# Stage borders, first group norm, z projection and expert tiles of a three-stage fp32 kernel

### Which function is being tuned?

```python
# x: (16, 64, 32, 32) fp32: 16 images of 1024 tokens with 64 channels
x = cross_attention(x)                     # group norm, q/k/v, softmax over 1024 keys, 4 heads, x + h
t = to_tokens(x)                           # (16, 1024, 64)
t = t + mamba_fwd(_ln_t(t)) + mamba_bwd(_ln_t(t))
t = t + ffn(_ln_t(t))

def _ln_t(v, eps=1e-05):
    m = jnp.mean(v, axis=-1, keepdims=True)
    s = jnp.var(v, axis=-1, keepdims=True)
    return (v - m) / jnp.sqrt(s + eps)

def _mamba3(x, in_proj, ...):
    z, xbc, dt = jnp.split(x @ in_proj, ...)
    ...                                    # causal convolution of 4 taps on xbc, scan over 1024 tokens
    yg = y.reshape(b, l, D_INNER) * jax.nn.silu(z)
    return rms_norm(yg) * norm_w @ out_proj

def ffn(x):                                # 8 experts, top 2
    router_probs = jax.nn.softmax(x @ router_w + router_b, axis=-1)
    top_p, top_i = jax.lax.top_k(router_probs, K)
    top_p = top_p / jnp.sum(top_p, axis=-1, keepdims=True)
    expert_out = jnp.einsum('bnd,edc->bnec', x, expert_w) + expert_b
    gathered = jnp.take_along_axis(expert_out, top_i[..., None], axis=2)
    return jnp.einsum('bnk,bnkc->bnc', top_p, gathered)
```

### What was edited?

The preparation of the Mamba weights and the layer norm of pair 0 move from the head of the Mamba block into the last attention pair (`LN_IN`, `SET_IN` and others number the sections). The layer norms of the first two expert pairs move from the head of the expert block into Mamba units 28 to 31. The preparation of the expert constants moves from VectorE to GpSimd. The group norm's root of pairs 1 to 7 moves from GpSimd (`pow`) to ScalarE (`Ln`, `Exp`), its scale from section 17 to 19, and each pair's mean follows its statistics. The z projection reads its second half of the tokens from the shifted copy in the lower 64 rows. The transposes of the last Mamba unit come later. In the expert stage centring is done in four 64x64 tiles that put the second half of the tokens in the other image's rows; the experts' products put them back, and the swap by DMA goes.

```diff
-                            root(1, GN_REST)                 # GpSimd
+                        if not prev and sec == GN_ROOT_IN:   # ScalarE
+                            act.wait_ge(s_var, 2)
+                            act.activation(gn_log[:, GN_REST], var[:, GN_REST], ACT.Ln).then_inc(s_gnlog, 1)
+                            act.wait_ge(s_gnlog, 1)
+                            act.activation(rstd[:, GN_REST], gn_log[:, GN_REST], ACT.Exp, scale=-0.5).then_inc(s_rstd, 1)
-GN_SCALE_IN = 17
+GN_ROOT_IN, GN_SCALE_IN = 17, 19
+LN_IN = {24: ("mean", 0), 25: ("mean", 1), 27: ("var", 0), 28: ("var", 1)}
+LN_SQUARE_IN, LN_RSTD_IN, LN_TAPS_IN = (25, 26), 29, 30
+SET_IN = (17, 18, 19, 20, 21, 22, 23, 24, 25)
...
+                        if not more and made is not None and made[0] == "mean":
+                            ln_centre(made[1], at, made)
+                        if not more and sec in SET_IN:
+                            set_up(SET_IN.index(sec))
+                        if not more and sec == LN_TAPS_IN:
+                            ln_taps()
...
+def norm_in(w):
+    if w % UNITS_M == 1 and w // UNITS_M + 1 < PAIRS:
+        return w // UNITS_M + 1
+    return {ALL_UNITS - 4: PAIRS, ALL_UNITS - 2: PAIRS + 1}.get(w)
...
                     for h in range(2):
-                        pe.matmul(take(("z", v, h))[:, :], w_z[:, d, :], src(0, h * HALF, HALF),
+                        rows, start = slice(h * C, (h + 1) * C), PAD + h * (1 + HALF)
+                        pe.matmul(take(("z", v, h))[:, :], w_z[rows, d, :], taps[rows, img, start:start + HALF],
                                   start=True, stop=True).then_inc(s_full, 1)
...
-                ln_mean(0)
-                ln_var(0)
                 pe.wait_ge(s_set, N_SET)
                 project(0)
...
-                    transpose_scaled_c(w)
+                    if ahead:
+                        transpose_scaled_c(w)
                     ...
                     own_tokens(w, 0)
+                    if not ahead:
+                        transpose_scaled_c(w)
...
+                def expert_tokens(pair):
+                    dve.wait_ge(s_rstd, pair * 2)
+                    dve.tensor_tensor(k.tokens[:, pair - PAIRS, 0:HALF], xc[:, 0:HALF], ln_buf[:, 0:HALF], ALU.mult).then_inc(s_etok, 1)
+                    for img in range(2):
+                        rows, other = slice(img * C, (img + 1) * C), slice((1 - img) * C, (2 - img) * C)
+                        dve.tensor_tensor(k.tokens[other, pair - PAIRS, HALF:N], xc[rows, HALF:N], ln_buf[rows, HALF:N],
+                                          ALU.mult).then_inc(s_etok, 1)
...
                 def centred(p):
                     for h in range(2):
-                        mm = pe.matmul(route_ps[:, h, :], centre[:, :], k.X[:, p, half_cols(h)], start=True, stop=True)
+                        for img in range(2):
+                            mm = pe.matmul(route_ps[rows(img if h == 0 else 1 - img), h, :], centre[rows(img), rows(img)],
+                                           k.X[rows(img), p, half_cols(h)], start=True, stop=True)
...
                 def experts(p, e):
-                            mm = pe.matmul(out_ps[rows(img if h == 0 else 1 - img), h, :], w_expert[rows(img), e, :],
-                                           gated[rows(img), n % RING_E, h, :], start=False, stop=(e == EXPERTS - 1),
+                            there = img if h == 0 else 1 - img
+                            mm = pe.matmul(out_ps[rows(img), h, :], w_expert[rows(there), e, :],
+                                           gated[rows(there), n % RING_E, h, :], start=False, stop=(e == EXPERTS - 1),
                                            skip_group_check=True)
...
-                centred(0)
-                variance(0)
                 router(0)
-                centred(1)
-                variance(1)
+                pe.wait_ge(s_logits_in, 1)
                 router(1)
+                pe.wait_ge(s_set, N_E_SET)
                 transpose_gates(0)
...
                 def result(p):
                     dve.wait_ge(s_expert, (p + 1) * EXPERTS)
-                    wait(dve, s_out[p % 2], p // 2 * 64)
-                    dve.tensor_tensor(k.X[:, p, half_cols(0)], k.X[:, p, half_cols(0)], out_ps[:, 0, :], ALU.add).then_inc(s_fin, 1)
-                    dve.wait_ge(s_swapped[p % 2], (p // 2 + 1) * 32)
-                    dve.tensor_tensor(y_swap[:, p % 2, :], x_swap[:, p % 2, :], out_ps[:, 1, :], ALU.add).then_inc(s_fin, 1)
+                    for h in range(2):
+                        dve.tensor_tensor(k.X[:, p, half_cols(h)], k.X[:, p, half_cols(h)], out_ps[:, h, :], ALU.add).then_inc(s_fin, 1)
```

More of the change, by code:

```diff
@@ L68, in gate_selector @@
             for e in range(EXPERTS):
-                sel[:, part * 2 * EXPERTS + img * EXPERTS + e, e, img, :] = 1.0
+                for half in range(2):
+                    sel[half, part * 2 * EXPERTS + img * EXPERTS + e, e, img if half == 0 else 1 - img, :] = 1.0
     return sel.reshape(P, -1)
@@ L134, in pack_moe @@
                 row = part * 2 * EXPERTS + img * EXPERTS
-                b_expert[half, row:row + EXPERTS, img if half == 0 else 1 - img, :] = b_e
-    w_expert, w_router = np.tile(w_e.transpose(1, 0, 2).reshape(1, C, -1), (2, 1, 1)), np.zeros((2, C, 2, EXPERTS), np.float32)
+                b_expert[half, row:row + EXPERTS, img, :] = b_e
+    w_expert, w_router = np.tile(w_e.transpose(1, 0, 2).reshape(1, C, -1), (2, 1, 1)), np.zeros((2, C, 2, 2, EXPERTS), np.float32)
     for img in range(2):
-        w_router[img, :, img, :] = np.asarray(inputs["L1_ffn_router_w"])
+        for half in range(2):
+            w_router[img if half == 0 else 1 - img, :, half, img, :] = np.asarray(inputs["L1_ffn_router_w"])
     return lay_out(MOE_PACK, {
@@ L186, in setup_phase @@
     k.gn_b = keep("gn_b", [P, PAIRS])
+    k.w_z = keep("w_z", [P, 2, D_INNER])
+    k.w_tok = keep("w_tok", [P, 2, 2, D_TOK])
+    k.w_out = keep("w_out", [P, 2, C])
+    k.bias_parts = keep("bias_parts", [P, 2, D_TOK], BF16)
+    k.a_neg = keep("a_neg", [P, 2, M_HEADS])
+    k.skip_diag = keep("skip_diag", [P, 2, M_HEADS, P])
+    k.strict = keep("strict", [P, 2, P], F32R)
+    k.eps = keep("eps", [P, 1])
+    k.taps = keep("taps", [P, 2, TAPS_W])
     k.w_attn = k.keep_weights(early, "attention_weights", ATTN_PACK)
@@ L198 @@
 RING = 8
+PAD = 3
+TAPS_W = PAD + N + 5
+EPS_LN = 1e-5
 PROJECT = (("k", 0), ("k", 1), ("q", 0), ("q", 1))
@@ L219, in projected_in @@
         return "fold", 1
-    if at < len(PROJECT):
-        return (PROJECT[at][0], group + 1, PROJECT[at][1]) if more or group + 1 < GROUPS else None
+    if at < len(PROJECT) and (more or group + 1 < GROUPS):
+        return PROJECT[at][0], group + 1, PROJECT[at][1]
     if group == 0:
@@ L225, in projected_in @@
         return "v", 1, at - len(PROJECT)
+    if not more and sec in LN_IN:
+        return LN_IN[sec]
     return None
@@ L356, in attention_phase @@
         s_olog = sem("s_olog")
+        s_gnlog = sem("s_gnlog")
+        s_set = sem("s_set")
+        s_fold = sem("s_fold")
+        s_aexp = sem("s_aexp")
+        s_centred = sem("s_centred")
+        s_lnsq = sem("s_lnsq")
+        s_lnlog = sem("s_lnlog")
+        s_lnrstd = sem("s_lnrstd")
+        s_top = sem("s_top")
+        s_low_rows = [sem(f"s_low_rows{img}") for img in range(2)]
         GN_FIRST, GN_REST = slice(0, 1), slice(1, PAIRS)
@@ L492, in project @@
                 def project(p, at, use):
-                    if use is not None and use[0] != "fold":
+                    if use is not None and use[0] in ("v", "k", "q"):
                         (values if use[0] == "v" else high)(p, at, use)
+                    if use is not None and use[0] == "var":
+                        ln_log(use[1], at)
                 def leave(p, d):
@@ L519, in body, with ln_square, ln_log, ln_rstd @@
                             reciprocals(p, at, u - 1)
+                        if not prev and sec == GN_ROOT_IN:
[3 more added lines that the diff above has]
+                            act.activation(rstd[:, GN_REST], gn_log[:, GN_REST], ACT.Exp, scale=-0.5).then_inc(s_rstd, 1)
+                        if not more and sec in LN_SQUARE_IN:
+                            ln_square(LN_SQUARE_IN.index(sec))
+                        if not more and sec == LN_RSTD_IN:
+                            ln_rstd()
+                def ln_square(h):
+                    act.wait_ge(s_centred, h + 1)
+                    act.activation(ln_sq[:, half_cols(h)], ln_xc[:, half_cols(h)], ACT.Square).then_inc(s_lnsq, 1)
+                def ln_log(h, at):
+                    ps = full(act, PAIRS - 1, at, ("var", h))
+                    act.activation(ln_sq[:, half_cols(h)], ps[:, :], ACT.Ln, bias=k.eps[:, 0:1]).then_inc(s_lnlog, 1)
+                    act.wait_ge(s_lnlog, h + 1)
+                    act.sem_inc(s_free, 1)
+                def ln_rstd():
```

(54 more changed lines are left out.)

243 lines of the change are left out of this document (113 added, 130 removed).

### Where does the old version spend its time?

One profiled execution on the slowest core, in us unless ns is written; L12 is line 12 of the kernel. 1 busy time (PEld: TensorE's weight loads), 2 busy tenths in 40 slices (PEclk: granted clock), 3 DMA queues, 4 the chain that ended last, 5 costly groups with the idle time before them and its releaser, 6 DMA issues. The chain is left out here.

```text
span 2488.2 us, 50428 instructions
## 1 busy us (share of the span) xinstructions
PE 2378.2 (96%) x20744; PEld 1403.0 (56%) x20744; DVE 1625.3 (65%) x2114; ACT 1299.0 (52%) x2024; POOL 1765.8 (71%) x1095
## 2 busy tenths in 40 slices
PE   6989999999999999999999969999999999998698
PEld 3545545545445454445455437778777787787232
DVE  5776676666666766766766535677767766676477
ACT  3545555555555555555555535656665666665221
POOL 3767777777777777777777838777778787786132
PEclk9999999999999999999999979999999999999799
DMA  4000000000000000000000000000000000000021
GB/s 113 1 9 1 1 9 1 1 10 1 1 10 1 9 1 1 9 1 1 9 1 1 1 15 2 11 10 2 11 2 11 10 2 11 2 11 2 18 52 43
DMA packets 8788, 25.29 MB, mean 10 GB/s; under 512 B 1776, under 2 KB 1776, under 8 KB 8560
## 3 DMA queue, kind: packets, MB, share of 16 engines
q1 hardware_dynamic: 8272, 20.75, 3.5%
q10 hardware_dynamic: 288, 1.32, 0.2%
HBM read 11.57 MB, written 4.19 MB: 6 GB/s over the span
## 5 line engine op out<-in xcount | busy, mean ns | idle before, releaser
L436 POOL TENSOR_TENSOR sums<-sums,prob 128x1024 f32<-128x1024 f32 x384 | 921.1, 2399 | 260.7 <-ACT prob L467 229.9
L570 DVE TENSOR_REDUCE half_max<-rows 128x2 f32<-128x1024 f32 x508 | 621.9, 1224 | 360.4 <-PE rows L781 359.1
L467 ACT ACTIVATE prob<-scores 128x1024 f32<-128x1024 f32 x512 | 497.7, 1024 | 412.1 <-PE scores L805 405.0
L820 PE MATMUL o_acc<-prob,v_keys 128*64 128x512 f32 x2048 | 487.1, 597 | 0.0
L1667 POOL TENSOR_TENSOR da_mask<-consts,da_high 128x512 fp32r<-128x512 f32 x256 | 288.1, 1125 | 203.7 <-DVE da_low L1494 129.9
L1667 POOL TENSOR_TENSOR da_mask<-consts,da_low 128x512 fp32r<-128x512 f32 x256 | 307.4, 1201 | 0.0
L820 PEld LDWEIGHTS o_acc<-prob,v_keys 128*64 128x64 f32 x2048 | 142.4, 137 | 255.3 <-issue 228.3
L781 PE MATMUL rows<-k_hi,q_hi 64*128 64x512 f32 x1016 | 232.5, 454 | 20.8 <-DVE half_max L570 20.6
L781 PEld LDWEIGHTS rows<-k_hi,q_hi 64*128 64x128 f32 x1016 | 95.7, 184 | 211.2 <-issue 149.1
L436 POOL TENSOR_TENSOR sums<-prob 128x1024 f32<-128x1024 f32 x64 | 151.6, 2369 | 85.5 <-ACT prob L467 85.5
L805 PE MATMUL scores<-q_hi,k_lo 64*128 64x512 f32 x1024 | 203.5, 393 | 0.0
(11 more groups left out here) (238 smaller groups left out, 3666.1 us busy)
## 6 DMA issues: line engine op xcount, KB each, us to landing
taps<-taps SPq DMA_DIRECT2D x16, 256.0 KB, 2.9
X<-in_x_dram SPq DMA_DIRECT2D x6, 512.0 KB, 10.2
h_cond<-in_L_conv_q_cond_dram SPq DMA_DIRECT2D x16, 128.0 KB, 2.6
x_swap<-X SPq DMA_DIRECT2D x16, 128.0 KB, 2.4
out_dram<-X SPq DMA_DIRECT2D x16, 128.0 KB, 2.3
out_dram<-y_swap SPq DMA_DIRECT2D x16, 128.0 KB, 2.4
X<-in_x_dram SPq DMA_DIRECT2D x4, 256.0 KB, 4.6
h_cond<-in_L_conv_k_a_cond_dram SPq DMA_DIRECT2D x8, 128.0 KB, 2.6
```

The lines of the kernel that those rows point to most:

```text
L436: pool.tensor_tensor(sums[:, u % 2, :, :], so_far, prob[:, t % RING, :, :], ALU.add).then_inc(s_sum, 1)
L467: act.activation(prob[:, t % RING, :, :], scores[t % 2][:, :, :], ACT.Exp, scale=float(C) ** -0.5).then_inc(s_exp, 1)
L570: dve.tensor_reduce(half_max[:, u % 2, :, i // 2, i % 2], rows_at(p, r)[:, :, :], AX_X, ALU.max).then_inc(s_rows_free, 1)
L820: mm = pe.matmul(o_acc[head_rows(x), :], v_keys[:, 1 - m, b, h * C:(h + 1) * C], prob[:, t % RING, x, :], start=(b == 0), stop=(b == STEPS ...
```

### How fast was the old version?

| what | value |
|---|---|
| time, median of 3 runs | 2489.86 us (2488.24 to 2490.95) |
| profiled execution, its own time | 2490.3 us |
| its span | 2488.2 us |
| busy: PE / DVE / ACT / POOL | 2378.2 / 1625.3 / 1299.0 / 1765.8 us |
| PE busy from 1510 to 2050 us (inside the Mamba stage) | 536.66 of 540 us |
| PE busy from 1440 to 1480 us, in tens | 6.48, 4.84, 4.22, 5.58 us |
| PE busy from 120 to 130 and from 140 to 150 us | 7.75 and 6.07 us |

### What did the forecast say?

TensorE was taken as nearly always busy inside three successive stages, with serial chains at the two borders. Savings of 16 + 27 - 8 + 21 + 5 + 6 = 67 us gave 2423 us, taken as 2422 us, range 2402 to 2444.

### Did it help?

The kernel now needs 1.2% less time.

The kernel after takes 2458.85 us (median of 4 runs, 2458.36 to 2460.40), the kernel before 2489.43 us beside it: a ratio of 0.9878, 95% interval 0.9861 to 0.9895. It is faster by 30.6 us, less than half of the 67 us forecast, and outside the range of 2402 to 2444 us.

The account below looks back on a forecast made before the run.

Parts of the forecast that it names:

- second border: Between Mamba and expert stages: only the first router and gate chain, 13 us, remain of 34 us; about 21 us saved.
- z projection: Mamba stage: the two halves overlap in different 64-row parts of the array, saving 0.87 us in 31 units, 27 us.
- first border: Between attention and Mamba: layer norm, weight preparation and tap copy move into the last attention pair; about 16 us saved.
- Work taken from TensorE in the Mamba stage counts in full: Inside each stage TensorE is nearly always busy, so work taken from it there counts in full; no separate size.
- Late sections have room: Last attention pair: its late sections can take the work moved from the first border; basis of the 16 us.
- 8 us forecast as its price: Mamba stage: layer norm added for two expert pairs, four pairs of products at 1.89 us, costs 7.6 us.
- lump of 6 us: Group norm without the GpSimd root and last Mamba unit without early transposes: 6 us saved together, an estimate.
- Group norm: Attention stage: group norm without the GpSimd root saves time; counted within 6 us shared with the last Mamba unit's transposes.
- Expert stage: Centring in four 64x64 tiles saves about 0.87 us in six pairs, 5 us.
- The strongest way to slower: z halves do not overlap, and VectorE preparation delays GpSimd's attention sums, some 50 us; ends near 2500 us; slower: 0.02.

### Why was the prediction right in direction and twice too large?

The change makes the kernel faster by 30.6 us (ratio 0.9878), and 67 us were forecast. The main cause of the gain is the second border, between the Mamba and the expert stage. The layer norm of the first two expert pairs no longer stands in the serial head of the expert stage: from the block's start to the first expert product pass 14.0 us instead of 38.5, at the price of 11.1 us more in Mamba units 28 to 31. With this layer norm alone put back the kernel was about 12 us slower, with a head 23.2 us longer and units 11.0 us shorter. The main cause of the miss is the z projection, and the second the first border; these two terms fell short by 23 and 13 us.

- **The z projection in two 64-row tiles: 27 us forecast, about 4 us measured.** This is the step that failed. The forecast took 0.87 us off each of 31 units, because it took the two halves to overlap as eight 64x64 instructions do that take 1.02 us in the expert stage. With the projection alone put back on the full array the kernel took 3.4 us more (4.5 by ratios), and an average unit 25.34 instead of 25.22 us. In a middle unit of a pair of images the four z instructions did shrink from 1.89 to 1.38 us, but from the first segment sum ahead of them to the first bias product behind them only 0.22 us of 4.32 were saved. Where the rest of the 0.87 us went, two runs show. With the PSUM banks freed earlier z took 1.13 us, so 0.25 us was the second half's wait for a bank that VectorE was still reading. With half of z's columns on the full array, which takes 1.05 us with no change of tiling, the same place was 0.46 us shorter than with the pair; beside the bank wait that leaves 0.21 us at the changes between 128-row and 64-row products, about half of it before z starts and half behind. The last 0.19 us is missing with the half of the columns too, and its cause is open. The Trainium skill, "TensorEngine Tiling (Array Packing)", Key Properties, states that changing the tiling mode drains the engine; the 0.21 us agree with it. And in every fourth unit, beside which the next pair's layer norm is made, the second half waits for VectorE's product, the halves follow each other in 1.12 us each, and the unit is 0.11 us longer than with the full array.
- **Work taken from TensorE in the Mamba stage counts in full: half right.** With only half of z's columns computed, on the full array, the z group was 0.83 us shorter and the average unit 0.42 us, and the kernel was 12.7 us faster than with all of z on the full array. Less work for TensorE does shorten the units, but a pair of tiles that overlapped fully would have brought some 13 us, not 27.
- **First border, between attention and the Mamba stage: 16 us forecast, 3 us in the traces.** The head did go: the first z starts 1.0 us after the attention stage's end instead of 17. But that stage's last pair grew by 13 us. "Late sections have room" was wrong: the moved instructions delayed VectorE's row maxima, for which TensorE waited, and GpSimd's last running sums ended 8.8 instead of 6.9 us after the last exponential began. Next to GpSimd's sums, small VectorE instructions took up to thirteen times as long (a 64x4 copy 2.24 us against 0.17 us at the head; four `skip_diag` instructions 2.97 against 0.86 us). With all of it put back at the head the last pair was as short as before the change, and the kernel took 2461.35 us, 2 to 4 us more than the kernel after; with the weight preparation moved to the last sections it took 2458.01 us, no less than the kernel after within the intervals. The Trainium skill, "SBUF — State Buffer", Who interferes with whom, says that a VectorE instruction in a two-port mode, which copies and `tensor_scalar` can enter, and a GpSimd instruction shut each other out: the one issued later waits for the whole of the other. The 2.24 us, nearly one running sum (2.40 us), agree with that; no run shows the mode itself.
- **Second border: 21 us forecast, 24.5 measured at the head; 8 us forecast as its price, 11.1 paid.** Right in mechanism. Of the price, next to the run with this layer norm put back, 10.7 us lie before the last unit's decayed x and 0.3 behind it; up to there TensorE is busy for 8.4 us more, near the forecast, and idle for 2.4 us more, which the forecast left out. What it waits for there was not tested. The later transposes of the last unit, put into a lump of 6 us with the group norm, brought no gain: from its decayed x to the end of the block pass 25.8 us after and 24.5 before, and still 25.6 with the layer norm put back.
- **Group norm: 5.9 us in pair 0,** the other part of that lump. Section 18 went from 12.3 to 5.5 us; in the kernel before VectorE waited there for GpSimd's root and then spent 2.37 and 2.25 us on two instructions of seven columns, while TensorE waited 3.93 us for a row maximum. This was not tested alone, and pair 0 took 178.4 to 181.3 us in the traces of the kernel after and its variants, against 184.2 in the one trace before, so the size is uncertain by some 3 us. That the lump of 6 us comes close to the sum of its two parts is luck.
- **Expert stage: 5 us forecast, 4.9 measured.** The centring group takes 1.04 instead of 1.9 us: the tiles keep their gain on the array. But a pair takes 17.82 instead of 18.45 us, 0.63 less and not the 0.87 of the forecast; the first pair, which starts at the lower clock, gets 1.7 us shorter and makes up for it. So the number agrees in part by luck. None of this was tested alone, and the swap by DMA went in the same step.
- **A gain that the sum did not have:** the first two Mamba units are 2.4 us shorter. Both z groups there run at a granted clock of 0.50, the lower of the two levels (1.2 GHz), and take 2.08 us each instead of 3.75 and 3.62. With z back on the full array 1.2 of the 2.4 us were gone; the other half was not tested.

The strongest way to slower that was named, z halves that do not overlap and running sums delayed by the preparation, came true in part: the halves do not overlap in one unit of four, and the last sums came 1.9 us later. It cost far less than the 50 us that the prediction had put on it.

### What carries over to other kernels?

Price a pair of row tiles by its neighbours: here a lone pair between full-array groups lost 0.21 us at the two changes of tiling, and its second tile waited 0.25 us for a bank, a wait that in sequence had been hidden. Look at every kind of unit, not at one: the steady unit that was looked at first was not the one in four where the pair loses time. "This engine has idle time late in the stage" is no price for work moved there: ask what that engine does next, who waits for it, and which other engine's instructions make its own longer. A serial head of a stage is worth most when what is moved has a place where it delays nobody; what it costs there has to be put beside the gain for each piece.

### What did the runs show of the hardware that was not expected?

- VectorE's product of 128x512 fp32 took 682 ns with one input in PSUM and 1400 ns with both in SBUF beside GpSimd, whose masks grew from 1120 to 1357 ns. The variant of the kernel that wrote the exponentials to SBUF, to free a PSUM bank earlier, was 150 us slower. The Trainium skill, "SBUF — State Buffer", Who interferes with whom, states that a VectorE instruction with two SBUF inputs contends with a GpSimd instruction that reads SBUF; the two means agree with it.
- At the head of the Mamba stage, at the lower clock level and with no product running ahead of it, the pair of z tiles kept nearly all of its gain (3.75 to 2.08 us). At the higher level and between busy neighbours only 0.22 us of 4.32 were saved in its place. Which of the two differences matters, no run separates.
